# Output biases of a retention layer moved from GpSimd row additions into TensorE's accumulation, and a fourth key-value product in eight given to GpSimd

## The chip, the cores and the metric

The kernel runs on one core of one Trainium2 chip. The metric is device time in microseconds (us): 1203.74 us, the median of three runs of the kernel before (1203.45 to 1205.55). Engines are named as the profile names them: PE is TensorE, DVE is VectorE, ACT is ScalarE, POOL is GpSimd, SP is SyncE, which here only issues DMAs.

## The reference

Four blocks follow each other, each added to its input: a retention network of two layers (16 heads of 8 channels), a layer of experts with balanced assignment, an attention with a Laplacian weight, and a layer of experts with top-2 gates. The tokens are 4 x 1024, of 128 channels, all in float32. The change touches the first block alone, whose layer is, cut to its core:

```python
ln_x = layer_norm(x, ln1_g[i], ln1_b[i])
p = ln_x @ proj_w[i] + proj_b[i]
q, k, v, xo = jnp.split(p, 4, axis=-1)
scores = jnp.einsum('bhld,bhmd->bhlm', q, k) * D[None]      # D: decay gamma**(l-m)
ret = jnp.einsum('bhlm,bhmd->bhld', scores, v)
ret = ret * jax.nn.silu(xo)
ret = ret @ reto_w[i] + reto_b[i]
x = x + ret
h = layer_norm(x, ln2_g[i], ln2_b[i])
h = jax.nn.gelu(h @ ffn1_w[i] + ffn1_b[i], approximate=False) @ ffn2_w[i] + ffn2_b[i]
x = x + h
```

The biases in question are `reto_b` of the output projection and `ffn2_b` of the feed-forward layer, one row of 128 values per layer each.

## The kernel before

The tokens are 32 tiles of 128, handled in 8 groups of 4 tiles (512 tokens); with two layers that makes 16 passes k = 0 to 15 (`NK`). The retention is computed as a recurrence: for each of the 8 value channels dv of a head, the products key x value are scanned along the tokens with the head's decay (the state), and the state is multiplied by the query; PE adds up the eight keys of a head. One such step is T = 8k + dv. Four engines share it in a pipeline of 25 periods p of eight steps each; period p does the steps of pass k = p, and pieces of other passes beside them:

- DVE does the scan of every step (`scan_state`, L1345), the key-value product of the steps that are not POOL's (`key_value`, L1332, which reads the keys from PSUM), the two additions of a residual into R (`add_residual` L1361, `add_ffn` L1367), the gate (`gate_out`, L1352), and the statistics of the norms.
- POOL does the query product of every step (`query`, L1835), the key-value products of the steps in `ON_POOL` = (1, 4, 6) (L1826), the square roots of the norms once in a period (`root`, L1812 to L1818, four dependent small operations of which L1818 is the last), and it adds the two bias rows to R (`add_row`, L1839: `add_reto_b` in step 3, `add_ffn_b` in step 5). In passes 8 to 15 it also scales and shifts the final norm (L1852 and L1839 again), in periods 13 to 20.
- PE runs, in the order of its program within one period: the feed-forward output of pass p-4 (`ffn_out`, L744, 16 products), the transposes of the next input (L659), the sum over keys (`add_keys`, L722), the four projections of pass p+1 (`project`, L700) with the transposes for the feed-forward layer between the first and the second, the first two hidden products of pass p-3 (`hidden`, L712), the second sum over keys, the output projection of pass p-1 (`project_out`, L732), and the last two hidden products. A float32 product appears in the trace as two instructions.
- ACT writes the norms' results (L1038), copies the transposed inputs and the projections out of PSUM (L1046, L1053, L1076; the gate with Silu, ahead of which a table is loaded) and does the Gelu of the hidden products (L1082, with a table load too).
- SP copies the values of pass p+1 to all partitions of their head, by one DMA per dv (`replicate`, L568), once ACT has copied them.

Each engine has its own queue, in program order, and waits on counters; `after(n)` is the value that a counter has once item n is done. What the order of a period is stands in the loops `for p in range(PERIODS): for dv in range(HD)` of each engine, written out by hand. `ps_out` (one bank of PSUM, 512 float32 columns) takes the output projection, the feed-forward output and the scores of the experts in turn; the counters `res_done`, `y4_done` and `score_sb` tell that DVE has read each. With `reto_b_in` and `ffn_b_in` DVE knows that the bias is in R before it adds.

The four later blocks, from about 430 us on, aren't touched by the change.

## Time and profile before

| | before |
| --- | --- |
| median of 3 runs | 1203.74 us |
| the profiled execution's own time | 1203.99 us |
| its span, first to last instruction | 1201.9 us |
| busy in the span: PE, DVE, ACT, POOL | 719.6, 806.7, 537.3, 646.6 us |
| mean granted clock of TensorE | 0.819 |
| busy from 180 to 240 us: PE, DVE, ACT, POOL | 50.54, 51.98, 40.29, 59.30 of 60 us |

The profiled execution is 0.02% above the median, so the two can be set equal. A busy share over the whole span says little here, since the kernel is a row of blocks with different limits: the first one, up to some 420 us, holds all that the change touches, and it is read there in windows of its own. A row of the trace's list in order of time gives the start in us from the span's start, the length in us, the engine, the line, the operation, what it writes and reads, how many instructions are merged into it, and in brackets the idle time of the engine just before it with what ended it. The instructions of DVE and POOL overlap a little in such rows, so the cost of one is the distance between two starts.

### The profile page before, as it was taken

Reading aid. Unit: us, or ns where it says so; the run is one execution under the profiler, and the core shown is the slowest. Engines: PE = TensorE matmul, PEld = TensorE weight load, DVE = VectorE, ACT = ScalarE, POOL = GpSimd, SP = SyncE. Lnnn points to the kernel's source line nnn. Section 1 sums busy time; section 2 is a strip of 40 time slices with the busy share of each in tenths; the row PEclk is TensorE's granted clock in tenths of the full one; section 3 lists DMA queues with packets and bytes.
Section 4 is the critical chain, followed back from the end, with each engine's and each line's share of the span. In section 5 each row is a group of like instructions: output and inputs, shape, how many; then the busy total and the mean of one; then the engine's idle time right before and its main releaser. Section 6 shows DMA issues by size and latency. Waiting matters only on the chain.

```text
span 1201.9 us, 15751 instructions
## 1 busy us (share of the span) xinstructions
PE 719.6 (60%) x3925; PEld 480.0 (40%) x3925; DVE 806.7 (67%) x2298; ACT 537.3 (45%) x1169; POOL 646.6 (54%) x662
## 2 busy tenths in 40 slices
PE   2458888887767410000149836777678468878880
PEld 1124444434345300000127624555534247777770
DVE  2799898898853418888830167999945865444445
ACT  3346666666547500000024316777645225444444
POOL 1799999999965400000057732444421237777770
PEclk9679999999989555555559969999789559999995
DMA  3876564563320150000051120000011001111117
GB/s 100 210 158 142 124 152 108 135 138 82 71 79 18 35 140 0 0 0 0 0 170 53 51 77 1 1 1 1 1 38 33 1 16 46 50 48 50 48 49 218
DMA packets 68283, 79.52 MB, mean 66 GB/s; under 512 B 7521, under 2 KB 42721, under 8 KB 68225
## 3 DMA queue, kind: packets, MB, share of 16 engines
q1 hardware_dynamic: 61568, 65.21, 22.0%
q0 software_dynamic: 6656, 13.64, 3.5%
q8 instruction: 23, 0.38, 0.1%
q14 instruction: 36, 0.29, 0.1%
HBM read 31.71 MB, written 13.57 MB: 38 GB/s over the span
## 4 chain that ended last, share of the span: by engine, by line
issue 32%; POOL 30%; PE 17%; DVE 12%; ACT 5%; DMA 3%; POOLq 0%; SPq 0%; DVEq 0%; ACTq 0%
POOL x_rows L1941 5%; POOL top_d L1951 5%; DVE hid L1628 4%; POOL decays L1835 4%; POOL arena L1835 4%; POOL arena L1826 3%; POOL norm_rs L1814 3%; POOL R L1839 3%; PE ps L927 3%; PE ps L841 2%; PE ps L858 2%; DVE hid L1727 2%; PE ps L744 1%; PE ps L712 1%; PE ps L722 1%
## 5 line engine op out<-in xcount | busy, mean ns | idle before, releaser
L1884 POOL TENSOR_TENSOR xT<-dispatch,decays 128x512 f16<-128x512 f32 x2 | 2.1, 1046 | 182.9 <-DVE decays L1553 182.9
L806 PE MATMUL ps<-digits,count 128*128 128x16 f16 x56 | 10.9, 195 | 140.8 <-DVE xT L1492 140.8
L1941 POOL DMA_INDIRECT x_rows<-y_d,decays x72 | 77.5, 1076 | 30.8 <-issue 21.3
L1345 DVE TENSOR_TENSOR_SCAN decay_rows<-ps,decay_rows,arena 128x512 f32<-128x512 f32 x64 | 81.2, 1270 | 15.7 <-POOL arena L1826 15.1
L1038 ACT ACTIVATE xn<-R,norm_nb,norm_rs 128x128 f32<-128x128 f32 x160 | 64.8, 482 | 58.2 <-POOL norm_nb L1818 57.8
L1918 POOL TENSOR_TENSOR hid<-hid 128x512 f32<-128x512 f32 (+3 forms) x48 | 47.9, 997 | 78.3 <-DVE hid L1628 51.4
L1628 DVE RECIPROCAL hid<-hid 128x512 f32<-128x512 f32 (+3 forms) x32 | 83.2, 2619 | 7.8 <-ACT hid L1181 7.5
L1951 POOL DMA_INDIRECT top_d<-x_rows,decays x72 | 71.4, 992 | 29.7 <-issue 19.5
L1345 DVE TENSOR_TENSOR_SCAN decay_rows<-ps,arena 128x512 f32<-128x512 f32 x64 | 77.4, 1210 | 13.8 <-POOL arena L1826 13.8
L1233 ACT ACTIVATE hid<-ps,k_slots 128x128 f32<-128x128 f32 x288 | 81.7, 373 | 2.7 <-PE ps L986 2.7
L1835 POOL TENSOR_TENSOR arena<-decay_rows,q_quads 128x512 f32<-128x512 f32 x64 | 81.0, 1276 | 0.9 <-DVE decay_rows L1345 0.8
L1835 POOL TENSOR_TENSOR decays<-decay_rows,q_quads 128x512 f32<-128x512 f32 x64 | 81.4, 1275 | 0.0
L1124 ACT ACTIVATE xT<-xT 128x512 f16<-128x512 f16 x2 | 1.2, 621 | 178.8 <-POOL xT L1884 178.8
L986 PE MATMUL ps<-q_quads,moe_w 128*128 128x128 f32 x576 | 79.1, 282 | 2.1 <-ACT q_quads L1226 1.6
L995 PE MATMUL ps<-moe_w,hid 128*128 128x128 f32 x576 | 79.9, 282 | 0.3 <-ACT hid L1233 0.3
L712 PE MATMUL ps<-xT,ffn_w 128*128 128x512 f32 x128 | 67.1, 636 | 15.4 <-ACT x_rows L1076 13.9
L744 PE MATMUL ps<-ffn_w,hid 128*128 128x128 f32 x512 | 64.0, 286 | 20.0 <-ACT hid L1082 12.2
L744 PEld LDWEIGHTS ps<-ffn_w,hid 128*128 128x128 f32 x512 | 61.1, 199 | 33.2 <-ACT hid L1082 23.8
L986 PEld LDWEIGHTS ps<-q_quads,moe_w 128*128 128x128 f32 x576 | 72.6, 198 | 3.0 <-ACT hid L1233 2.3
L907 PE MATMUL ps<-R,hid 128*128 128x128 f32 x288 | 49.6, 317 | 36.6 <-POOL hid L1922 19.1
L995 PEld LDWEIGHTS ps<-moe_w,hid 128*128 128x128 f32 x576 | 70.8, 194 | 1.1 <-ACT hid L1233 0.5
L1332 DVE SCALAR_TENSOR_TENSOR arena<-psb,vectors,moe_w 128x512 f32<-128x512 f32 x80 | 58.1, 726 | 15.8 <-DMA moe_w<-v_sb 15.8
(281 smaller groups left out, 2029.5 us busy)
## 6 DMA issues: line engine op xcount, KB each, us to landing
moe_w<-v_sb SPq DMA_DIRECT2D x128, 256.0 KB, 4.9
X<-in_L_attn_x_dram SPq DMA_DIRECT2D x4, 512.0 KB, 6.0
moe_w<-in_L_ffn_w_dram SPq DMA_DIRECT2D x8, 256.0 KB, 4.8
moe_w<-in_L_ffn_w_dram SPq DMA_DIRECT2D x1, 2048.0 KB, 9.5
tokens_d<-xn SPq DMA_DIRECT2D x8, 256.0 KB, 2.3
decay_rows<-in_L_ffn_W_dram SPq DMA_DIRECT2D x1, 2048.0 KB, 10.2
R<-moe_d SPq DMA_DIRECT2D x4, 512.0 KB, 6.1
y_d<-xn SPq DMA_DIRECT2D x8, 256.0 KB, 2.3
```

The lines of the kernel that those rows point to most:

```text
L712: nc.tensor.matmul(ps_ring[(f + 1) % 2][:, :], ffn1_w[:, l, P * f:P * (f + 1)], xT[:, 1, :], start=True, stop=True).then_inc(h_ps, 1)
L744: m = nc.tensor.matmul(ps_out[:, P * j:P * (j + 1)], hid[:, k % 2, f, P * j:P * (j + 1)], ffn2_w[:, l, f, :], start=(f == 0), stop=(f == F ...
L986: m = nc.tensor.matmul(ps_bh[u][:, P * f:P * (f + 1)], w1_now[:, k, P * f:P * (f + 1)], block_xT[:, u, :], start=True, stop=True)
L995: m = nc.tensor.matmul(ps_by[u], rows512[:, u, P * f:P * (f + 1)], w2_now[:, k, P * f:P * (f + 1)], start=f == 0, stop=f == FF - 1)
L1038: a = nc.scalar.activation(dst[:, j, :], rows_of(src, k)[:, j, :], ACT.Identity, bias=norm_nb[:, u, c + j:c + j + 1], scale=norm_rs[:, u, ...
L1233: a = nc.scalar.activation(rows512[:, u, P * f:P * (f + 1)], ps_bh[u][:, P * f:P * (f + 1)], ACT.Relu, bias=b1_now[:, k, f:f + 1])
L1332: nc.vector.scalar_tensor_tensor(kv_ring[:, T % 4, :], ps_keys[k % 2], proj_bc[:, l, 1:2], v_rep[:, T % HD, :], ALU.add, ALU.mult).then_in ...
L1345: nc.vector.tensor_tensor_scan(state[:, dv, :], gamma_ps.to_broadcast([P, 512]), kv_ring[:, T % 4, :], state[:, dv, 511:512] if k % 2 else ...
L1628: nc.vector.reciprocal(recip_sb[:, i % 2, 0:n], z_sb[i % 3][:, 0:n]).then_inc(recip_ok, 1)
L1835: nc.gpsimd.tensor_tensor(qs_ring[T % 8], state[:, dv, :], q_sb[:, k % 2, :], ALU.mult).then_inc(qs_ok, 1)
L1941: nc.gpsimd.indirect_dma_start(out=block_x[:, b % 4, :], out_offset=None, in_=y_d, in_offset=bass.IndirectOffsetOnAxis(ap=token_of[:, b:b ...
L1951: nc.gpsimd.indirect_dma_start(out=top_d, out_offset=bass.IndirectOffsetOnAxis(ap=choice_of[:, b:b + 1], axis=0), in_=block_y[:, b % 4, :] ...
```

## The change

Both bias rows are no longer added by POOL. PE adds them in PSUM: a product whose weights are the first column of the identity, repeated over 128 columns, picks row 0 of the bias (the row stands in all 128 partitions) and writes it to all 512 columns of `ps_out`, as the start of the accumulation; the products proper then accumulate onto it. For the feed-forward output this product stands at the head of `ffn_out`, behind its waits. For the output projection it stands in a function of its own, `project_bias`, one step earlier than `project_out`, and takes over the waits for the bank. DVE's two additions wait for the norm that reads R instead of for the bias. `ON_POOL` becomes (1, 3, 5, 6), so POOL does four key-value products in eight and DVE four instead of five.

```diff
--- before.py
+++ after.py
@@ -31,7 +31,7 @@
 TOK = NT * P
 LAYERS = 2
 HEADS, HD = 16, 8
-ON_POOL = (1, 4, 6)
+ON_POOL = (1, 3, 5, 6)
 EPS = 1e-5
 NE = 8
 CAP = TOK // NE
@@ -356,9 +356,7 @@
         sum_ps = counter("sum_ps", "pe")
         ret_sb = counter("ret_sb", "dve")
         y_ps = counter("y_ps", "pe")
-        reto_b_in = counter("reto_b_in", "pool")
         res_done = counter("res_done", "dve")
-        ffn_b_in = counter("ffn_b_in", "pool")
         t4_ps = counter("t4_ps", "pe")
         t4_sb = counter("t4_sb", "act")
         h_ps = counter("h_ps", "pe")
@@ -723,14 +721,25 @@
                                          start=a == 0, stop=a == 1)
                 m.then_inc(sum_ps, 1)
 
+            first_row = ident[:, 0:1].to_broadcast([P, P])
+
+            def bias_out_rows(row):
+
+                nc.tensor.matmul(ps_out[:, :].rearrange("p (j n) -> p j n", j=4), first_row,
+                                 row.unsqueeze(1).to_broadcast([P, 4, P]), start=True, stop=False)
+
+            def project_bias(k):
+                pe.wait_ge(res_done, after(k - 1))
+                pe.wait_ge(y4_done, after(max(k - 3, -1)))
+                pe.wait_ge(score_sb, after(max(k - 8 - NG, -1)))
+                bias_out_rows(reto_b[:, k // NG, :])
+
             def project_out(k):
                 l = k // NG
                 pe.wait_ge(ret_sb, after(k))
-                pe.wait_ge(y4_done, after(max(k - 3, -1)))
-                pe.wait_ge(score_sb, after(max(k - 8 - NG, -1)))
                 for j in range(4):
                     m = nc.tensor.matmul(ps_out[:, P * j:P * (j + 1)], ret[:, k % 2, P * j:P * (j + 1)], reto_w[:, l, :],
-                                         start=True, stop=True)
+                                         start=False, stop=j == 3)
                 m.then_inc(y_ps, 1)
 
             def ffn_out(k):
@@ -739,10 +748,11 @@
                 pe.wait_ge(res_done, after(min(k + 2, NK - 1)))
                 pe.wait_ge(score_sb, after(max(k - 6 - NG, -1)))
                 pe.wait_ge(y4_done, after(k - 1))
+                bias_out_rows(ffn2_b[:, l, :])
                 for j in range(4):
                     for f in range(FF):
                         m = nc.tensor.matmul(ps_out[:, P * j:P * (j + 1)], hid[:, k % 2, f, P * j:P * (j + 1)],
-                                             ffn2_w[:, l, f, :], start=(f == 0), stop=(f == FF - 1))
+                                             ffn2_w[:, l, f, :], start=False, stop=j == 3 and f == FF - 1)
                 m.then_inc(y4_ps, 1)
 
             def scores(k):
@@ -777,6 +787,8 @@
                         scores(p - 9)
                     if dv == 5 and NG <= p - 8 < NK:
                         turn_score(p - 8)
+                    if dv == 5 and 0 <= p - 1 < NK:
+                        project_bias(p - 1)
                     if dv == 6 and 0 <= p - 1 < NK:
                         project_out(p - 1)
                     if dv >= 5 and 0 <= p - 3 < NK:
@@ -1356,13 +1368,13 @@
 
             def add_residual(k):
                 dve.wait_ge(y_ps, after(k))
-                dve.wait_ge(reto_b_in, after(k))
+                dve.wait_ge(normed, after(norm_list.index(("in", k))))
                 r = flat(rows_of(R, k))
                 nc.vector.tensor_tensor(r, r, ps_out[:, :], ALU.add).then_inc(res_done, 1)
 
             def add_ffn(k):
                 dve.wait_ge(y4_ps, after(k))
-                dve.wait_ge(ffn_b_in, after(k))
+                dve.wait_ge(normed, after(norm_list.index(("ffn", k))))
                 r = flat(rows_of(R, k))
                 nc.vector.tensor_tensor(r, r, ps_out[:, :], ALU.add).then_inc(y4_done, 1)
 
@@ -1838,14 +1850,6 @@
                 r = rows_of(R, k)
                 return nc.gpsimd.tensor_tensor(r, r, row.unsqueeze(1).to_broadcast([P, 4, P]), ALU.add)
 
-            def add_reto_b(k):
-                pool.wait_ge(normed, after(norm_list.index(("in", k))))
-                add_row(k, reto_b[:, k // NG, :]).then_inc(reto_b_in, 1)
-
-            def add_ffn_b(k):
-                pool.wait_ge(normed, after(norm_list.index(("ffn", k))))
-                add_row(k, ffn2_b[:, k // NG, :]).then_inc(ffn_b_in, 1)
-
             def scale_final(k):
                 pool.wait_ge(normed, after(norm_list.index(("fin", k - NG))))
                 r = rows_of(R, k)
@@ -1867,10 +1871,6 @@
                         key_value(T + 1)
                     if 0 <= T - 1 < HD * NK:
                         query(T - 1)
-                    if dv == 3 and p < NK:
-                        add_reto_b(p)
-                    if dv == 5 and 0 <= p - 3 < NK:
-                        add_ffn_b(p - 3)
                     if dv == 2 and NG <= p - 5 < NK:
                         scale_final(p - 5)
                     if dv == 4 and NG <= p - 5 < NK:
```

On PE, one period of the steady stretch, from the fourth projection to the next input's transposes; `ps<-reto_w,ret` is the output projection, `ps<-ffn_w,hid` the feed-forward output. Before:

```order
L700 MATMUL ps<-xT,proj_w 128x512 [waits proj_sb,in_T]
L712 MATMUL ps<-xT,ffn_w 128x512 [waits proj_sb,h_sb,ffn_T] x2
L722 MATMUL ps<-arena,small 32x512 [waits ret_sb,qs_ok]
L722 MATMUL ps<-arena,small 32x512 x3
L732 MATMUL ps<-reto_w,ret 128x128 [waits score_sb,y4_done,ret_sb]
L732 MATMUL ps<-reto_w,ret 128x128 x3
L712 MATMUL ps<-xT,ffn_w 128x512 [waits h_sb,ffn_T] x2
L744 MATMUL ps<-ffn_w,hid 128x128 [waits score_sb,y4_done,res_done,h_sb]
L744 MATMUL ps<-ffn_w,hid 128x128 x15
L659 MATMUL ps<-small,xn 128x128 [waits ffn_T,score_T,in_T,normed]
```

The same place in the changed kernel, whose line numbers differ (`ps<-repeated,small` is the bias product):

```order
L698 MATMUL ps<-xT,proj_w 128x512 [waits proj_sb,in_T]
L728 MATMUL ps<-repeated,small 128x512 [waits score_sb,y4_done,res_done]
L710 MATMUL ps<-xT,ffn_w 128x512 [waits proj_sb,h_sb,ffn_T] x2
L720 MATMUL ps<-arena,small 32x512 [waits ret_sb,qs_ok]
L720 MATMUL ps<-arena,small 32x512 x3
L741 MATMUL ps<-reto_w,ret 128x128 [waits ret_sb]
L741 MATMUL ps<-reto_w,ret 128x128 x3
L710 MATMUL ps<-xT,ffn_w 128x512 [waits h_sb,ffn_T] x2
L728 MATMUL ps<-repeated,small 128x512 [waits score_sb,y4_done,res_done,h_sb]
L754 MATMUL ps<-ffn_w,hid 128x128 x16
L657 MATMUL ps<-small,xn 128x128 [waits ffn_T,score_T,in_T,normed]
```

One bias product has come in ahead of the first two hidden products, with the waits for the bank that the output projection had; the other stands between the last two hidden products and the feed-forward output and has the latter's waits.

On POOL, the same stretch from the key-value product of step 1 (the counter `v_rep_in1` names the step) to the root of the norms. Before:

```order
L1826 TENSOR_TENSOR arena<-moe_w,k_slots 128x512 [waits scanned,proj_sb,v_rep_in1]
L1835 TENSOR_TENSOR decays<-decay_rows,q_quads 128x512 [waits sum_ps,proj_sb,scanned]
L1835 TENSOR_TENSOR arena<-decay_rows,q_quads 128x512 [waits sum_ps,proj_sb,scanned] x2
L1826 TENSOR_TENSOR arena<-moe_w,k_slots 128x512 [waits scanned,proj_sb,v_rep_in4]
L1835 TENSOR_TENSOR arena<-decay_rows,q_quads 128x512 [waits sum_ps,proj_sb,scanned]
L1839 TENSOR_TENSOR R<-R,repeated 128x512 [waits normed]
L1835 TENSOR_TENSOR arena<-decay_rows,q_quads 128x512 [waits sum_ps,proj_sb,scanned]
L1826 TENSOR_TENSOR arena<-moe_w,k_slots 128x512 [waits scanned,proj_sb,v_rep_in6]
L1835 TENSOR_TENSOR decays<-decay_rows,q_quads 128x512 [waits sum_ps,proj_sb,scanned]
L1839 TENSOR_TENSOR R<-R,repeated 128x512 [waits normed]
L1835 TENSOR_TENSOR decays<-decay_rows,q_quads 128x512 [waits sum_ps,proj_sb,scanned]
L1812 TENSOR_TENSOR norm_ve<-norm_mv,eps 128x8 [waits normed,norm_moments]
```

And in the changed kernel:

```order
L1838 TENSOR_TENSOR arena<-moe_w,k_slots 128x512 [waits scanned,proj_sb,v_rep_in1]
L1847 TENSOR_TENSOR decays<-decay_rows,q_quads 128x512 [waits sum_ps,proj_sb,scanned]
L1847 TENSOR_TENSOR arena<-decay_rows,q_quads 128x512 [waits sum_ps,proj_sb,scanned]
L1838 TENSOR_TENSOR arena<-moe_w,k_slots 128x512 [waits scanned,proj_sb,v_rep_in3]
L1847 TENSOR_TENSOR arena<-decay_rows,q_quads 128x512 [waits sum_ps,proj_sb,scanned] x2
L1838 TENSOR_TENSOR arena<-moe_w,k_slots 128x512 [waits scanned,proj_sb,v_rep_in5]
L1847 TENSOR_TENSOR arena<-decay_rows,q_quads 128x512 [waits sum_ps,proj_sb,scanned]
L1838 TENSOR_TENSOR arena<-moe_w,k_slots 128x512 [waits scanned,proj_sb,v_rep_in6]
L1847 TENSOR_TENSOR decays<-decay_rows,q_quads 128x512 [waits sum_ps,proj_sb,scanned] x2
L1824 TENSOR_TENSOR norm_ve<-norm_mv,eps 128x8 [waits normed,norm_moments]
```

Both additions of a row are gone, and the products of steps 3 and 5 have come in the place of that of step 4: 12 operations of 512 columns before the root become 11.

## Rows read from the trace of the kernel before

**Rows 1.** The profile's first part: busy time, share of the span, instructions.

```profile
PE 719.6 (60%) x3925; PEld 480.0 (40%) x3925; DVE 806.7 (67%) x2298; ACT 537.3 (45%) x1169; POOL 646.6 (54%) x662
```

**Rows 2.** Busy time by stretches: steady periods and tail; PEclk is the granted clock.

```profile
180.00:240.00 60.00, 50.54 (x273) 27.66 (x273) 51.98 (x104) 40.29 (x69) 59.30 (x56) 1.00 0.55 123
360.00:420.00 60.00, 34.17 (x187) 25.55 (x185) 24.37 (x135) 38.69 (x88) 31.56 (x34) 0.76 0.09 27
```

**Rows 3.** POOL in order of time, in one steady period.

```profile
206.47 1.28 POOL L1839 TENSOR_TENSOR R<-R,repeated 128x512 f32<-128x512 f32 x1
207.70 1.27 POOL L1835 TENSOR_TENSOR arena<-decay_rows,q_quads 128x512 f32<-128x512 f32 x1
...
213.83 0.22 POOL L1812 TENSOR_TENSOR norm_ve<-norm_mv,eps 128x8 f32<-128x8 f32 x1
...
216.29 1.27 POOL L1835 TENSOR_TENSOR decays<-decay_rows,q_quads 128x512 f32<-128x512 f32 x1
```

**Rows 4.** DVE in the same period: its longest wait, and a product.

```profile
200.41 1.28 DVE L1345 TENSOR_TENSOR_SCAN decay_rows<-ps,decay_rows,arena 128x512 f32<-128x512 f32 x1 [2.19 <-POOL arena L1826]
...
211.95 0.72 DVE L1332 SCALAR_TENSOR_TENSOR arena<-psb,vectors,moe_w 128x512 f32<-128x512 f32 x1
```

**Rows 5.** PE and one row of ACT in that period, in order of time.

```profile
201.65 1.07 PE L722 MATMUL ps<-decays,small 128*32 128x512 f32 x8 [0.79 <-POOL decays L1835]
203.60 0.60 PE L659 MATMUL ps<-small,xn 128*128 128x128 f32 x4
204.04 1.02 PE L700 MATMUL psb<-xT,proj_w 128*128 128x512 f32 x2
204.90 1.94 PE L700 MATMUL ps<-xT,proj_w 128*128 128x512 f32 x4
206.90 1.10 PE L712 MATMUL ps<-xT,ffn_w 128*128 128x512 f32 x2
207.38 1.28 ACT L1076 ACT_TABLE_LOAD   x1 [0.63 <-DVE ret L1352]
209.51 1.10 PE L712 MATMUL ps<-xT,ffn_w 128*128 128x512 f32 x2 [1.52 <-ACT x_rows L1076]
210.54 1.07 PE L722 MATMUL ps<-arena,small 128*32 128x512 f32 x8
215.19 3.84 PE L744 MATMUL ps<-ffn_w,hid 128*128 128x128 f32 x32 [0.78 <-ACT hid L1082]
218.86 0.60 PE L659 MATMUL ps<-small,xn 128*128 128x128 f32 x4
220.07 1.06 PE L722 MATMUL ps<-decays,small 128*32 128x512 f32 x8 [0.61 <-POOL decays L1835]
```

**Rows 6.** POOL's last operation of the root, ends of periods 2, 4, 11, 12, 15.

```profile
85.86 0.21 POOL L1818 TENSOR_TENSOR norm_nb<-zeros,norm_ms 128x12 f32<-128x12 f32 x1
...
124.02 0.21 POOL L1818 TENSOR_TENSOR norm_nb<-zeros,norm_ms 128x12 f32<-128x12 f32 x1
...
252.97 0.20 POOL L1818 TENSOR_TENSOR norm_nb<-zeros,norm_ms 128x8 f32<-128x8 f32 x1
272.06 0.21 POOL L1818 TENSOR_TENSOR norm_nb<-zeros,norm_ms 128x12 f32<-128x12 f32 x1
...
339.04 0.22 POOL L1818 TENSOR_TENSOR norm_nb<-zeros,norm_ms 128x16 f32<-128x16 f32 x1
```

**Rows 7.** PE and DVE in order of time, first and last periods of the tail.

```profile
338.38 6.49 PE L744 MATMUL ps<-ffn_w,hid 128*128 128x128 f32 x32 [5.86 <-issue]
...
350.93 3.54 PE L712 MATMUL ps<-xT,ffn_w 128*128 128x512 f32 x4
...
391.03 0.69 DVE L1367 TENSOR_TENSOR R<-R,ps 128x512 f32<-128x512 f32 x1 [9.39 <-PE ps L744]
```

**Rows 8.** The copies of the values: landing over all 128, one period's issue.

```profile
DMA to landing us min/median/max: 3.1/4.9/7.6
205.62 8.38 SPq L568 DMA_DIRECT2D moe_w<-v_sb  x8
```

## The prediction

> **What bounds the kernel now.** I read the busy times of the whole span first [rows 1]: DVE leads with 67%, POOL has 54%, and nothing is full. That is a mean over blocks, so I took the busy times by stretches next. In the steady part of the retention block POOL is busy 59.30 of 60 us, DVE 51.98, PE 50.54, at a granted clock of 1.00; in the tail, from 360 us on, no engine is near full and the clock is 0.76 on average [rows 2]. The change touches nothing else, so both stretches are weighed apart.
>
> The list in order of time says how full POOL is. Two starts of 512-column operations lie 1.23 us apart (206.47 to 207.70) [rows 3]. From the root of period 4 to that of period 11 a period is (252.97 - 124.02)/7 = 18.42 us [rows 6]. By the code it holds 8 queries, 3 key-value products and 2 bias rows, 13 x 1.23 = 16.0 us, and the root, from 213.83 to the next query at 216.29, 2.46 us [rows 3]. The sum is 18.45: POOL never rests, and sets the period. DVE waits 2.19 us for POOL's product of step 1 in each period [rows 4], so DVE isn't the bound.
>
> The order on PE has to be read as a ring, since PE also waits in every period. From one sum over keys (201.65) to the next (220.07) it is 18.42 us too [rows 5]. Two waits in it are for the POOL-paced engines. The sum over keys itself could have started when the four transposes had been issued, 0.44 us (203.60 to 204.04) after 218.86, at 219.30, and started at 220.07: 0.77 us of waiting for POOL. And ACT's Silu table load at 207.38 waited for DVE's gate; the fourth projection was finished at 206.84 (204.90 + 1.94), so it could have started at about 206.90, 0.48 us earlier, and the second hidden product at 209.51 with it. What is left, 18.42 - 0.77 - 0.48 = 17.17 us, is the ring of PE and ACT alone: this is the next bound, 1.25 us below POOL's.
>
> **The change part by part.**
>
> *POOL.* Two rows removed, one product added, each of the same shape and 1.23 us by [rows 3]: 18.42 - 1.23 = 17.19 us for the steady period. In periods 0 to 2 only one row is removed (the feed-forward row starts in period 3) and one product added: nothing. Periods 3 and 4 took (124.02 - 85.86)/2 = 19.08 us each, periods 5 to 11 (252.97 - 124.02)/7 = 18.42, period 12 19.09, and periods 13 to 15, with the final scale and shift on POOL, (339.04 - 272.06)/3 = 22.33 [rows 6]. POOL alone would give 1.23 in each of 13 periods, 16.0 us.
>
> *DVE.* One product fewer in a period. It is free time on an engine that waits for POOL 2.19 us already [rows 4]: worth nothing by itself, and it lets POOL have 1.23 us less work without DVE becoming late. I count 0.
>
> *PE, bias of the output projection.* A 512-column float32 product costs 0.86 us between starts (204.04 to 204.90) [rows 5]; the trace has none with a repeated column as weights, so the bounds are this 0.86 and the 1.03 of the hidden product that starts behind a wait (209.51 to 210.54); I take 0.86, since the shape is the same. It stands behind the fourth projection, where PE does one hidden product and then waits 1.52 us for ACT's gate. In the ring without POOL that wait is shorter: the second hidden product starts 2.13 us after the table load, at 206.90 + 2.13 = 209.03, and bias and first hidden product end at 206.90 + 0.86 + 1.0 = 208.76. So it is hidden by ACT's table load and Silu, with 0.27 us to spare: 0. Without that cover it would cost 0.86. Its waits are new to this place; the latest, for DVE's addition of the feed-forward output, is the row at step 3, and PE is at step 5, so it is long over.
>
> *PE, bias of the feed-forward output.* It stands behind the wait for the last Gelu, so the 0.78 us in which PE idles there [rows 5] don't cover it. All of 0.86 is on the ring: 17.17 + 0.86 = 18.03 us, above POOL's 17.19. The ring is the new bound of the steady periods.
>
> *The sum in periods 3 to 15.* Periods 3, 4 and 12 go to the larger of POOL's 19.08 - 1.23 = 17.85 and 18.03: 3 x 1.05 = 3.2 us gained. Periods 5 to 11: 7 x (18.42 - 18.03) = 2.7. Periods 13 to 15 stay with POOL, far above the ring: 3 x 1.23 = 3.7. Together 9.6 us.
>
> *The tail.* Periods 16 to 19 each still have a feed-forward output and no scans. DVE waits for it, 9.39 us the last time [rows 7], and the transposes, norms and Gelus of the next period follow on it, so what is put in front of it is paid in full. The first starts at 338.38 and takes 6.49 us [rows 7], where one in the steady part takes 3.84 [rows 5], so the clock is low in a part of it; the bias product costs 0.86 at the full clock and twice that, 1.7, at half. One such at a value between, 1.3, and three at 0.86. In period 16 the last `project_bias` stands ahead of the hidden products, which take 3.54 us for two there [rows 7], 1.77 each, half clock, and no Silu hides it: 1.3 again, between 0.86 and 1.77. POOL's rows in the tail are off the path, since its next root waits for DVE. Tail: 1.3 + 2.6 + 1.3 = 5.2 us lost (bounds 4.3 and 7.0).
>
> *Sum.* -9.6 + 5.2 = -4.4 us against the profiled execution's own 1203.99 (span 1201.9 and 2.1 around it), which is 0.25 above the median: 1199.6, less that 0.25, some **1199.4 us**. The blocks behind are left as they are.
>
> The Trainium skill's page "Perfetto Trace Analysis", section Identifying the Most-Contended Engine, would have the engine with the highest occupancy optimised first, and would judge TensorE by its weight loads rather than its busy time. By that rule PE has room (27.66 of 60 us in weight loads, [rows 2]) and only POOL's 59.30 counts, so all of 16.0 us would come. The ring above speaks against it: its parts are waits and latencies, which no busy share shows.
>
> **The rivals.**
>
> *POOL stays the bound.* This is what the Trainium skill's rule on the most-contended engine ("Perfetto Trace Analysis", named above) comes to.
>
> As a mechanism of this kernel: if the ring takes the second bias in too, the period is POOL's 17.19 (17.85 in periods 3, 4 and 12). For it: the ring was worked out from one period, with 1.25 us of slack against 0.86 added and POOL's 1.23 removed, so 0.8 decides. Against it: the Gelu ahead of the feed-forward output can't move. Time: 16.0 gained, 5.2 lost: 1203.74 - 10.8 = 1193 us.
>
> *The values' copies bind, and it comes to nothing.* When POOL and DVE run ahead of PE, the next pass's values are the last to arrive. They are issued at 205.62 and land 4.9 us later in the median, but up to 7.6 [rows 8], against 6.33 us to DVE's next use, its product at 211.95 [rows 4]. If they hold the period at 18.4, only periods 3, 4, 12 (3 x 0.68) and 13 to 15 (3.7) gain: 5.7 - 5.2 = 0.5, so 1203 us.
>
> *Slower: both bias products are on the ring.* If ACT's gate doesn't cover the first, or a product with a repeated column costs more than 0.86, the ring is 17.17 + 2 x 0.86 = 18.89 us, above POOL's old period. Then periods 3, 4, 12 gain 0.6 together, 5 to 11 lose 7 x 0.47 = 3.3, 13 to 15 gain 3.7, and the tail loses 5.2 to 7: 1203.74 + 4.2 to 6, about 1209 us. It decides from where 10 ring periods and the tail eat the rest: 57.2 + 128.9 - 10 r + 3.7 = 5.2, r = 18.46 us. For it: the cover has only 0.27 us to spare.
>
> **How the numbers follow.** I give the forecast 0.47, POOL as the bound 0.17, the copies 0.21, the slower case 0.15. About 0.2%, 2.4 us, is what a measurement of this kernel can tell from no change. The forecast's own spread (a ring 0.3 us off moves ten periods by 3 us) puts about a tenth of it within 0.2%: faster 0.43 + 0.17 = 0.60, same 0.04 + 0.21 = 0.25, slower 0.15. The range from 1192.5 to 1206 takes in POOL's case and the copies, and leaves out most of the slower one.
>
> **What would show it.** Right: root to root 18.0 us in periods 5 to 11 and some 21.1 in 13 to 15, small waits of POOL in each steady period where it had none, PE's sum over keys following the transposes without waiting for POOL, the first bias product inside the old wait of PE for ACT's gate, and feed-forward outputs 0.86 longer, with a tail from the last root of period 15 to the end of the block some 5 us longer. POOL case: root to root 17.2 and POOL without idle time. Copies: DVE's or POOL's product waiting for the DMA. Slower: second hidden product starting right behind the bias and the first, with a ring above 18.5. It is wrong in its ground if the later blocks move by more than 1 us.

## The result and the profile after

The changed kernel takes 1192.16 us, the median of four runs (1190.85 to 1193.43), against 1203.78 us for the kernel before; the ratio is 0.9894, 95% interval 0.9878 to 0.9911. The forecast was 1199.4 us with a range from 1192.5 to 1206, so the gain is 11.6 us instead of 4.4. The profiled execution took 1191.26 us, with a span of 1189.2. Its busy times and the same two stretches as in [rows 1, 2]:

```profile
PE 738.1 (62%) x3989; PEld 488.0 (41%) x3989; DVE 795.5 (67%) x2282; ACT 536.9 (45%) x1169; POOL 625.9 (53%) x646
```

```profile
180.00:240.00 60.00, 56.63 (x282) 30.23 (x281) 53.54 (x108) 40.11 (x66) 57.06 (x54) 1.00 0.53 119
360.00:420.00 60.00, 33.33 (x163) 25.75 (x161) 23.12 (x115) 31.74 (x70) 22.31 (x26) 0.64 0.09 27
```

PE has risen from 50.54 to 56.63 busy us in the steady stretch, and POOL has fallen from 59.30 to 57.06: it rests now. In the tail the mean clock is 0.64 instead of 0.76.

POOL's last operation of the root in periods 3, 4, 7, 8 and 9, and ACT's copies of the next pass's values in the same periods, from the list in order of time of the changed kernel (the first two pairs are periods 3 and 4):

```profile
103.04 0.21 POOL L1830 TENSOR_TENSOR norm_nb<-zeros,norm_ms 128x12 f32<-128x12 f32 x1
112.14 0.68 ACT L1088 ACTIVATE v_sb<-ps,vectors 128x512 f32<-128x512 f32 x1
120.88 0.21 POOL L1830 TENSOR_TENSOR norm_nb<-zeros,norm_ms 128x12 f32<-128x12 f32 x1
130.13 0.68 ACT L1088 ACTIVATE v_sb<-ps,vectors 128x512 f32<-128x512 f32 x1
...
172.43 0.20 POOL L1830 TENSOR_TENSOR norm_nb<-zeros,norm_ms 128x8 f32<-128x8 f32 x1
184.11 0.68 ACT L1088 ACTIVATE v_sb<-ps,vectors 128x512 f32<-128x512 f32 x1
...
189.60 0.20 POOL L1830 TENSOR_TENSOR norm_nb<-zeros,norm_ms 128x8 f32<-128x8 f32 x1
202.10 0.68 ACT L1088 ACTIVATE v_sb<-ps,vectors 128x512 f32<-128x512 f32 x1
207.64 0.20 POOL L1830 TENSOR_TENSOR norm_nb<-zeros,norm_ms 128x8 f32<-128x8 f32 x1
220.09 0.68 ACT L1088 ACTIVATE v_sb<-ps,vectors 128x512 f32<-128x512 f32 x1
```

This is the case in ten rows. The copies, which PE's projections pace, come every 17.99 us from the first pair on (130.13 - 112.14, 202.10 - 184.11, 220.09 - 202.10). The roots come every 17.2 us in periods 5 to 8 (189.60 - 172.43 = 17.17) and every 18.0 us after them (207.64 - 189.60 = 18.04). The distance from root to copy grows from 9.1 us to 12.5 and then stands still. PE was at its own pace all along; POOL ran ahead of it until the end of period 8.

Where the time went, by the roots of [rows 6] and their counterparts; the stretch that is called the first block here ends with the write of `keys_d` to memory, which already belongs to the routing of the second block:

| stretch | before | after | gained | forecast |
| --- | --- | --- | --- | --- |
| start to the root of period 2 | 85.86 | 85.23 | 0.6 | 0 |
| periods 3 and 4 | 38.16 | 35.65 | 2.5 | 2.1 |
| periods 5 to 8 | 73.69 | 68.72 | 5.0 | 1.6 |
| periods 9 to 11 | 55.26 | 54.03 | 1.2 | 1.2 |
| period 12 | 19.09 | 19.29 | -0.2 | 1.1 |
| periods 13 to 15 | 66.98 | 61.98 | 5.0 | 3.7 |
| root of period 15 to the block's end | 91.55 | 95.65 | -4.1 | -5.2 |
| the rest, to the end of the span | 771.31 | 768.65 | 2.7 | 0 |

The first block gained 10.0 us. The rest is unchanged code; it is the three later blocks of the reference's four, though the text ahead of the prediction counts four of them. In the profiled executions of the twelve further kernels, which don't touch it either, it took 768.66 to 770.81 us. The changed kernel's 768.65 lies at the lower end of that spread and the 771.31 of the kernel before 0.5 us above its upper end. So most of the 2.7 us is what such profiles differ by anyway; whether anything of it is systematic stays open.

### The profile page after: what moved, and what is told of

The parts are those of the page before. It is cut to its first block, busy times and chain, and to the rows that moved or that the text cites. A ratio compares the mean times of both kernels' runs of the same rounds, so it can differ in the third digit from the quotient of the medians.

```text
span 1189.2 us, 15845 instructions
## 1 busy us (share of the span) xinstructions
PE 738.1 (62%) x3989; PEld 488.0 (41%) x3989; DVE 795.5 (67%) x2282; ACT 536.9 (45%) x1169; POOL 625.9 (53%) x646
## 4 chain that ended last, share of the span: by engine, by line
issue 30%; PE 28%; POOL 18%; DVE 13%; ACT 7%; DMA 4%; SPq 0%; DVEq 0%; POOLq 0%; ACTq 0%
POOL top_d L1951 5%; POOL x_rows L1941 5%; DVE hid L1640 4%; PE ps L754 4%; PE ps L710 3%; PE ps L939 3%; PE ps L853 3%; PE ps L720 2%; PE ps L870 2%; PE ps L698 2%; DVE hid L1739 2%; POOL decays L1847 2%; POOL arena L1838 2%; DMA x_rows<-y_d,decays 1%; POOL norm_rs L1826 1%
## 5 line engine op out<-in xcount | busy, mean ns | idle before, releaser
L818 PE MATMUL ps<-digits,count 128*128 128x16 f16 x56 | 10.9, 194 | 141.0 <-DVE xT L1504 141.0
L1838 POOL TENSOR_TENSOR arena<-moe_w,k_slots 128x512 f32<-128x512 f32 x64 | 81.4, 1272 | 12.5 <-DMA moe_w<-v_sb 12.5
L1951 POOL DMA_INDIRECT top_d<-x_rows,decays x72 | 71.4, 992 | 28.7 <-issue 18.9
L919 PE MATMUL ps<-R,hid 128*128 128x128 f32 x288 | 46.8, 304 | 40.9 <-POOL hid L1918 21.0
L1238 ACT ACTIVATE q_quads<-ps 128x128 f32<-128x128 f32 x72 | 20.0, 277 | 107.4 <-PE ps L990 107.4
L818 PEld LDWEIGHTS ps<-digits,count 128*128 128x128 f16 x56 | 5.8, 104 | 146.3 <-DVE xT L1504 146.3
```

The lines of the kernel that those rows point to most:

```text
L1838: nc.gpsimd.tensor_tensor(kv_ring[:, T % 4, :], v_rep[:, T % HD, :], k_sb[:, k % 2, :], ALU.mult).then_inc(kv_pool, 1)
L1951: nc.gpsimd.indirect_dma_start(out=top_d, out_offset=bass.IndirectOffsetOnAxis(ap=choice_of[:, b:b + 1], axis=0), in_=block_y[:, b % 4, :] ...
```

## The experiments

Two theories on the steady periods stood against each other. **A, a reserve:** a slower ring holds nobody up until PE has fallen behind POOL by all the slack between them. **B:** periods 9 to 11 are bound by something in those periods. A third, **C, a lock,** is on the end of the block: DVE's additions of R to X, whose two operands are both in the engines' memory, and POOL's operations shut each other out.

### The feed-forward bias ahead of the wait for the Gelu

```diff
-                pe.wait_ge(h_sb, after(4 * k + 3))
                 pe.wait_ge(res_done, after(min(k + 2, NK - 1)))
                 pe.wait_ge(score_sb, after(max(k - 6 - NG, -1)))
                 pe.wait_ge(y4_done, after(k - 1))
                 bias_out_rows(ffn2_b[:, l, :])
+                pe.wait_ge(h_sb, after(4 * k + 3))
```

> The changed kernel with one edit: the bias product of the feed-forward output stands ahead of the wait for the last Gelu, in the 0.78 us that PE idles there. Theory A (a reserve): the ring of PE and ACT, 18.0 us a period with the bias, held nobody up in periods 3 to 8 of the changed kernel, because PE could fall behind POOL by some 4 us before the copies of the values came late; from period 9 on it set the pace. Then the ring falls to 17.2 here, PE never falls behind, and periods 5 to 11 all take 17.2 us from root to root (18.0 before in 9 to 11): 2.5 us from these, 1 to 1.5 from period 12, and 0.8 in each of three tail periods, together some 6 us below the changed kernel, about 1186 us. Rival B (the slower periods 9 to 11 come from something in those periods, such as other transfers beside the values' copies): they stay at 18.0, and only the tail gains, about 1190 us.

Measured: 1187.81 us (1184.33 to 1188.55), ratio to before 0.9859 (0.9836 to 0.9881). Roots of periods 4, 8 and 11, with two of ACT's copies of the values between them, in order of time:

```profile
120.58 0.21 POOL L1830 TENSOR_TENSOR norm_nb<-zeros,norm_ms 128x12 f32<-128x12 f32 x1
...
189.37 0.20 POOL L1830 TENSOR_TENSOR norm_nb<-zeros,norm_ms 128x8 f32<-128x8 f32 x1
...
214.22 0.68 ACT L1088 ACTIVATE v_sb<-ps,vectors 128x512 f32<-128x512 f32 x1
...
231.35 0.68 ACT L1088 ACTIVATE v_sb<-ps,vectors 128x512 f32<-128x512 f32 x1
...
240.94 0.20 POOL L1830 TENSOR_TENSOR norm_nb<-zeros,norm_ms 128x8 f32<-128x8 f32 x1
```

(240.94 - 189.37)/3 = 17.19 us: periods 9 to 11 are as fast as those before. The copies themselves come 17.13 us apart (231.35 - 214.22), so the ring alone is as short as that, and the values' copy stays 7.6 to 8.0 us behind the root. B falls in this run: the same transfers run in these periods, and nothing slows. The edit moves one product by one wait. Up to the root of period 12 this kernel is 4.1 us ahead of the changed one. The tail gained only 0.1 us (95.52 against 95.65), where 0.8 in each of three periods was expected; what stood in its way is told at the lock below.

### The output bias where nothing covers it, and a doubled feed-forward bias

```diff
-                    if dv == 5 and 0 <= p - 1 < NK:
-                        project_bias(p - 1)
                     if dv == 6 and 0 <= p - 1 < NK:
+                        project_bias(p - 1)
                         project_out(p - 1)
```

> The changed kernel with one edit: the bias product of the output projection stands directly ahead of the output projection, where nothing covers it. Both theories have a ring of 18.0 + 0.86 = 18.9 us. Theory A (a reserve): PE falls behind by 1.1 us in periods 3 and 4 and by 1.7 in each after, so the pace of 17.2 ends about period 6 or 7 instead of 8, and from then on a period takes 18.9: some 2 x 1.7 + 4 x 0.9 = 7 us above the changed kernel, about 1199 us. Rival B (periods 9 to 11 alone are bound by the ring): periods 5 to 8 stay at 17.2, and 9 to 12 take 18.9, 3.5 us above, about 1195.5 us. In the step of the tail where the product stood ahead of the hidden products, up to 1 us may come back under either.

```diff
                 pe.wait_ge(y4_done, after(k - 1))
+                nc.tensor.matmul(ps_out[:, :].rearrange("p (j n) -> p j n", j=4), first_row,
+                                 ffn2_b[:, l, :].unsqueeze(1).to_broadcast([P, 4, P]), start=True, stop=True)
                 bias_out_rows(ffn2_b[:, l, :])
```

> The changed kernel with the bias product of the feed-forward output issued twice (the first is overwritten). It doubles the suspected cost, on the ring and in the tail. Theory A (a reserve): ring 18.9 us, the pace of 17.2 ends by period 6 or 7, 7 us more there, and 0.9 to 1.7 us more for each of four outputs in the tail, 4 to 6 us: 11 to 13 above the changed kernel, about 1204 us. Rival B: 3.5 in periods 9 to 12 and the tail, about 1200 us.

Measured: 1199.98 us (ratio 0.9972, 0.9961 to 0.9982) and 1201.2 us (0.9982, 0.9967 to 0.9996). The roots of periods 5 to 8 of the one with the late bias, and the first product of DVE in the steady periods that waits for a transfer of values:

```profile
138.28 0.21 POOL L1829 TENSOR_TENSOR norm_nb<-zeros,norm_ms 128x8 f32<-128x8 f32 x1
...
153.41 0.75 DVE L1343 SCALAR_TENSOR_TENSOR arena<-psb,vectors,moe_w 128x512 f32<-128x512 f32 x1 [0.52 <-DMA moe_w<-v_sb]
...
155.49 0.21 POOL L1829 TENSOR_TENSOR norm_nb<-zeros,norm_ms 128x8 f32<-128x8 f32 x1
173.95 0.20 POOL L1829 TENSOR_TENSOR norm_nb<-zeros,norm_ms 128x8 f32<-128x8 f32 x1
...
192.75 0.20 POOL L1829 TENSOR_TENSOR norm_nb<-zeros,norm_ms 128x8 f32<-128x8 f32 x1
```

The wait of 0.52 us for the values lies in period 6; in the changed kernel the first such wait is in period 7 (0.26 us). Period 6 takes 17.2 us, period 7 already 18.5, periods 8 to 11 18.8 to 18.9. With the doubled product the pace breaks one period earlier still (18.60 in period 6). With the ring 0.9 us longer the reserve lasts two to three periods less, as A says; B had periods 5 to 8 untouched. Time alone would not have told them apart for the doubled product (1201.2, with 1204 and 1200 expected); the roots do. It fell short of the 1204 in the tail, which is 1.5 us longer than in the changed kernel (97.11 against 95.65) and not 4 to 6. The copies also price the output bias: with the late one they come 18.85 us apart, against 17.99 with it covered by the Silu, so uncovered it costs the ring 0.86.

### The biases alone, with three products on POOL

```diff
-ON_POOL = (1, 3, 5, 6)
+ON_POOL = (1, 4, 6)
```

> The changed kernel with the old split of the key-value products, three of eight on POOL: the biases alone are moved. POOL has 11 operations of 512 columns in a steady period, 15.9 to 16.0 us, and DVE with five products about 16.6. Theory A (a reserve): the faster pace only uses up the reserve sooner; where POOL ends period 11 is set by the ring, so the same within 1 us as the changed kernel; a period takes 16.6 to 17 up to about period 6 and 18.0 after. Periods 13 to 15, paced by POOL, take about 1 us less each: 1188 to 1192 us. Rival B: every period up to 8 gains 0.5 us more, and the time is 1186 to 1188 us. The rival on the fourth product (that it is what lets DVE keep up): the time rises above the changed kernel's 1192.

Measured: 1191.23 us (ratio 0.9895, 0.9873 to 0.9916). Period 5 takes 16.1 us, period 6 17.1, and from period 7 on they take 18.17 and 17.82 in turn, 18.0 in the mean. POOL's root of period 11 is at 242.48, against 243.63 in the changed kernel: POOL has 1.23 us less to do in each of 12 periods, 14.8 us, and got 1.2 of it. A holds: how far POOL comes is set by the ring. So with the feed-forward bias where it is, the fourth product on POOL bought nothing that can be told.

### The fourth product alone

```diff
-ON_POOL = (1, 4, 6)
+ON_POOL = (1, 3, 5, 6)
```

> The kernel before with only the second part of the change: four key-value products on POOL, both bias rows still there. POOL has 14 operations of 512 columns in a steady period: 18.42 + 1.23 = 19.65 us, DVE waits more, PE's ring of 17.2 is far below. Expected: periods 5 to 11 at 19.6 us, one more product in each of 16 periods, 19.7 us: about 1223 us. Rival (DVE's shorter period counts for something): less than 15 us more.

Measured: 1220.25 us (ratio 1.0125, 1.011 to 1.014). Root to root is (267.20 - 149.34)/6 = 19.64 us in periods 6 to 11, as forecast, 1.22 above [rows 6]. The block ends 18.9 us later (449.51 against 430.59), near the 19.7 expected. The profiled span is 17.4 us longer (1219.3 against 1201.9), since the later blocks are 1.5 shorter, within their spread; the median is 15.7 us above that of the runs of before on the same chip (1204.56). The rest lies between executions of one kernel and stays open.

### The output bias alone

Three products on POOL, `project_bias` as in the change, the feed-forward rows added by POOL as before (the counter and the start of the accumulation, which go with it, are cut):

```diff
-                bias_out_rows(ffn2_b[:, l, :])
+                    if dv == 5 and 0 <= p - 3 < NK:
+                        add_ffn_b(p - 3)
```

> Only the output projection's bias on PE (the covered place), the feed-forward bias on POOL as before, three products on POOL. POOL has 12 operations: 17.2 us, DVE about 16.6, the ring of PE and ACT 17.2 without the second bias. Expected: 17.2 from root to root in periods 5 to 11 with no falling behind (values' copy stays about 8 to 9 us behind the root), 16.6 to 17 in periods 0 to 2, some 21.0 in 13 to 15, and no bias in the tail's outputs. About 16 to 17 us less than before up to the root of period 15 and a tail 0 to 2 us longer: 1187 us. If the first bias product were not hidden, the ring would be 18.0 and the copy would trail more with every period.

Measured: 1186.38 us (ratio 0.9853, 0.9832 to 0.9873). Periods 5 to 11 take 17.2 us, with the copy 7.7 to 7.9 us behind the root. This one bias, at the covered place, is worth more than the whole change (1192.16): it doesn't lengthen the ring (3.5 us less up to the root of period 15), and its tail has no feed-forward bias products (3.0 us less, 92.61 against 95.65).

### An idle product in the kernel before

```diff
                 pe.wait_ge(y4_done, after(k - 1))
+                nc.tensor.matmul(ps_out[:, :].rearrange("p (j n) -> p j n", j=4), ident[:, 0:1].to_broadcast([P, P]),
+                                 ffn2_b[:, l, :].unsqueeze(1).to_broadcast([P, 4, P]), start=True, stop=True)
```

> The kernel before with a bias product added ahead of each feed-forward output, whose result is overwritten; POOL still adds the rows. It prices the product on PE alone. Ring of PE and ACT 17.2 + 0.86 = 18.0, under POOL's 18.4: both theories expect root to root unchanged at 18.4 in periods 5 to 11 and no growth of the distance from root to the values' copy beyond 8 us. The tail from the root of period 15 on shows the product's price there: 0.86 at the full clock, 1.7 at half, times four, 3.4 to 6 us more than 91.6. About 1208 us.

Measured: 1208.28 us (ratio 1.0048, 1.0026 to 1.007). Roots 18.42 us apart, the copy 7.2 to 7.5 us behind: at POOL's old pace PE had room for the product in every steady period. What it costs is in the tail, where 3.4 to 6 us were expected. The profiled execution shows only 2.1 us more there (93.62 against 91.55). It is also the fastest of the six runs, which lie from 1205.08 to 1211.55 us, so the price in the median isn't shown by it; and in it the addition to X of period 15 took 1.58 us instead of 4.08, so two things are mixed.

### The lock at the end of the block

From the lists in order of time: DVE's addition to X in period 15 and the first operation of the root in periods 15 and 14, of the kernel before, and then the addition and the root of period 14 in the changed kernel:

```profile
331.25 4.08 DVE L1377 TENSOR_TENSOR X<-X,R 128x512 f32<-128x512 f32 x1
...
334.69 0.73 POOL L1812 TENSOR_TENSOR norm_ve<-norm_mv,eps 128x16 f32<-128x16 f32 x1
...
312.69 0.72 POOL L1812 TENSOR_TENSOR norm_ve<-norm_mv,eps 128x12 f32<-128x12 f32 x1
```

```profile
318.00 1.00 DVE L1389 TENSOR_TENSOR X<-X,R 128x512 f32<-128x512 f32 x1
...
300.59 0.22 POOL L1824 TENSOR_TENSOR norm_ve<-norm_mv,eps 128x12 f32<-128x12 f32 x1
```

The addition takes 0.66 to 0.73 us elsewhere in this kernel. The 4.08 us end at 335.33. POOL runs one operation of 512 columns after the other from before 331.25 up to 334.73; then the addition gets in, and it is the root's small operation, usually 0.22 us, that takes 0.73 beside it. The Trainium skill's page "SBUF — State Buffer", section Who interferes with whom, says that a VectorE instruction with two inputs in SBUF contends with a GpSimd instruction that reads SBUF, that the shared ports are an exclusive lock, and that the order of issue decides who blocks. The trace agrees, and goes further: the addition waited out three of POOL's operations, which follow each other without a gap. With the fourth product alone it waited out five:

```profile
348.25 5.97 DVE L1377 TENSOR_TENSOR X<-X,R 128x512 f32<-128x512 f32 x1
```

In the row the wait stands as length, not as idle time.

```diff
-                    if dv == 6 and NG <= p - 7 < NK:
-                        add_feat(p - 7 - NG)
                     if T < HD * NK:
                         scan_state(T)
                     if dv == 7 and 0 <= p - 1 < NK:
                         add_residual(p - 1)
+                    if dv == 7 and NG <= p - 7 < NK:
+                        add_feat(p - 7 - NG)
```

In the kernel before, this edit moves the addition to X behind the last scan and the residual of its period:

> The kernel before with one edit: DVE's addition to X of the finished normalised rows (two operands in the engines' memory) stands at the end of a period, behind the last scan and the residual, instead of ahead of the scan of step 6. Theory C (a lock): in period 15 that addition took 4.08 us in the kernel before and 1.00 in the changed one, where the usual is 0.66, because POOL's operations follow each other without a gap until the norms' root; the scans, the residual and the feed-forward output of period 16 came 3 us late, on a PE that had idled down to half clock. Then the addition is 0.7 to 1.0 us here, and from the root of period 14 to that of 16 it takes 2.5 to 4 us less than the 38.8 of before: about 1200.5 us. Rival: the long addition is a flaw of the record or hidden, and period 16 is shorter in the changed kernel for another reason; then 1203.5 us.

Measured: 1203.23 us, ratio 0.9999 (0.9985 to 1.0014). In order of time, what the edit moved:

```profile
332.96 0.66 DVE L1361 TENSOR_TENSOR R<-R,ps 128x512 f32<-128x512 f32 x1
333.54 1.15 DVE L1377 TENSOR_TENSOR X<-X,R 128x512 f32<-128x512 f32 x1
...
334.65 3.84 PE L744 MATMUL ps<-ffn_w,hid 128*128 128x128 f32 x32 [0.78 <-ACT hid L1082]
```

The mechanism is right: 1.15 us instead of 4.08, the feed-forward output starts at 334.65 instead of 338.38 and runs at the full clock, 3.84 us instead of 6.49, and period 16 takes 12.7 us instead of 15.9. The gain is not: periods 17 and 18 take 17.85 and 15.34 instead of 16.39 and 12.82, and the block ends at the same time. There the granted clock is lower (0.66 from 360 to 370 us, against 1.00 before), and the same eight hidden products take longer, first in the kernel before and then in this one:

```profile
366.96 3.85 PE L712 MATMUL ps<-xT,ffn_w 128*128 128x512 f32 x8
```

```profile
365.05 5.96 PE L712 MATMUL ps<-xT,ffn_w 128*128 128x512 f32 x8
```

So 3 us saved ahead of the tail were given back inside it, 2.1 of them in these products, where PE had the lower clock; that the clock alone takes them all back was not separated by a run. The same edit in the kernel with the early bias:

> The changed kernel with two edits: the feed-forward bias product ahead of the wait for the last Gelu, and DVE's addition to X at the end of a period. With the first alone the addition took 3.52 us in period 15 and the feed-forward output of period 16 waited 2.98 us for DVE's residual. Theory C: 0.7 to 1.0 us instead, and periods 15 and 16 together take 34.5 to 36 us instead of 38.6: about 1184.5 us, below both kernels. Rival: no change from 1187.8.

Measured: 1182.53 us (1182.37 to 1183.13; ratio 0.9831, 0.9812 to 0.985), 5.3 us below the early bias alone; the addition is 0.68 us and periods 15 and 16 take 33.5 together instead of 38.6. Here the gain stayed for the larger part: the block ends 4.2 us earlier. What the early bias had cost at this place shows in its own rows, kernel with the early bias alone:

```profile
313.89 3.52 DVE L1389 TENSOR_TENSOR X<-X,R 128x512 f32<-128x512 f32 x1
...
320.42 2.08 PE L728 MATMUL ps<-repeated,small 128*128 128x512 f32 x2 [2.98 <-DVE R L1373]
```

The addition took 3.5 us there, PE stood 2.98 us for the residual behind it, and the product ran at half clock (granted clock 0.50 over its row, 2.08 us, against 1.02 at the full one). In the ten kernels that have the addition at its old place it takes from 1.00 to 5.97 us in period 15. I read this as depending on where DVE arrives between POOL's operations, so that any shift of the schedule redraws it; no run varied that alone.

### The tail

```diff
-                bias_out_rows(ffn2_b[:, l, :])
+                if k < 12:
+                    bias_out_rows(ffn2_b[:, l, :])
```

with POOL's row addition back for passes 12 to 15, in step 5 of periods 15 to 18 (not in the cut shown):

> The changed kernel, but POOL adds the feed-forward bias of the last four passes (12 to 15), whose rows fall in periods 15 to 18. Theory: the tail's loss of 4.1 us (95.65 against 91.55) is PE's bias products in it. Then the tail, from the root of period 15, is 2.6 to 4 us shorter and period 15 is up to 1.2 longer for POOL's row: about 1189.5 us. Rival: the tail's loss comes from PE's clock alone (0.64 mean from 360 to 420 us against 0.76) and stays: 1193 us.

Measured: 1190.0 us (ratio 0.9895, 0.9876 to 0.9915). The tail takes 90.69 instead of 95.65 us, and period 15 23.07 instead of 21.37; from the root of period 14 on that is 3.3 us less in the profiled execution. The medians differ by 2.2 us, but the ratios to the kernel before (0.9895 and 0.9894) don't tell the two kernels apart, so the reading rests on the profiles. The last feed-forward output of the changed kernel, and of this one:

```profile
376.26 1.12 PE L728 MATMUL ps<-repeated,small 128*128 128x512 f32 x2 [1.17 <-ACT hid L1094]
377.22 3.73 PE L754 MATMUL ps<-ffn_w,hid 128*128 128x128 f32 x32
```

```profile
373.76 3.84 PE L757 MATMUL ps<-ffn_w,hid 128*128 128x128 f32 x32 [1.01 <-ACT hid L1098]
```

The bias product takes 0.96 us between starts and the rest 0.11 less, 0.85 net. So the products are a part of the tail's loss, as forecast. They aren't all of it: the eight hidden products of period 17 take 6.15 us in the changed kernel, against 3.85 in the kernel before, at a granted clock of 0.84 over that period instead of 1.00.

```profile
351.75 6.15 PE L710 MATMUL ps<-xT,ffn_w 128*128 128x512 f32 x8
```

### Both together, with three products

Early feed-forward bias, the later addition to X, and `ON_POOL` = (1, 4, 6):

> The changed kernel with both biases on PE, the feed-forward one ahead of the wait for the last Gelu, the addition to X at the end of a period, and three products on POOL. POOL 15.9, DVE 16.6, ring 17.2: the ring sets the steady pace, as POOL did with four products, so periods 5 to 11 gain nothing but the start, periods 0 to 2 gain 0.5 each and 13 to 15 about 1 each: 4 us below the 1182.5 of the same kernel with four products, about 1178.5 us. Rival (the fourth product on POOL is worth something once the ring is short): 1182 us or more.

Measured: 1178.28 us (1176.66 to 1180.79; ratio 0.9782, 0.9767 to 0.9797). It beats both kernels of the comparison, and the same kernel with four products by 4.3 us. PE is busy 58.63 and DVE 57.14 of 60 us in its steady part:

```profile
180.00:240.00 60.00, 58.63 (x283) 30.79 (x282) 57.14 (x113) 43.48 (x70) 55.32 (x54) 1.00 0.65 145
```

Its addition to X takes 0.68 us in period 15, and yet PE waits for the residual and runs the bias product at half clock, as it did with the lock. So that wait isn't the lock's alone:

```profile
312.29 2.08 PE L728 MATMUL ps<-repeated,small 128*128 128x512 f32 x2 [3.00 <-DVE R L1373]
```

And with the tail's feed-forward biases on POOL as well:

> As early_feat_three, with the feed-forward bias of the last four passes added by POOL. The tail's feed-forward outputs lose their bias products, 2.5 to 3.5 us, and period 15 gets a POOL operation, up to 1.2 us: about 1176.5 us. Rival (the tail's price is gone already, since the product now lies in PE's wait for the Gelu, 1.17 us there): no gain, or a loss of 1 us.

Measured: 1178.52 us (ratio 0.9781, 0.9768 to 0.9795): no gain that can be told, as the rival has it, whose reason is that the early product has its cover in the tail too. The rows bear that out for the last three outputs: PE waits up to 0.31 us for the Gelu behind the product, and 1.01 to 1.26 us without it. The first output has no such cover, and in the profile the block ends 2.5 us earlier (406.16 against 408.64), with the later blocks 1.6 longer. Whether that is a gain stays open.

## Why the prediction was wrong

**The ring was right.** 17.17 us before and 18.03 with the bias were worked out; the copies come 17.99 us apart, and with the bias in the Gelu's wait 17.13, with the roots at POOL's pace of 17.19. The Silu covers the output bias: the second hidden product starts 0.34 us after the first had ended,

```profile
203.86 1.02 PE L728 MATMUL ps<-repeated,small 128*128 128x512 f32 x2
203.95 1.28 ACT L1088 ACT_TABLE_LOAD   x1
...
204.71 1.02 PE L710 MATMUL ps<-xT,ffn_w 128*128 128x512 f32 x2
...
206.08 1.10 PE L710 MATMUL ps<-xT,ffn_w 128*128 128x512 f32 x2 [0.34 <-ACT x_rows L1088]
```

against the 0.27 worked out. POOL's own pace, worked out as 17.19, was 17.17 in periods 6 to 8.

**The step that failed** is "Periods 3, 4 and 12 go to the larger of" the two paces and "Periods 5 to 11: 7 x (18.42 - 18.03)". The larger pace holds only once the faster engine has used up the slack between the two. In the kernel before, that slack was in the rows: the sum over keys waited 0.77 us for POOL [rows 5], the values' copies came 1.4 us ahead of their use (6.33 less 4.9, [rows 4, 8]), and DVE waited 2.19 us for POOL [rows 4], 4.4 us in all, as an estimate made after the result. At 0.8 us a period that lasts five periods, and the measured distance from root to copy grew by 0.8 us in each of periods 5 to 8 (9.25, 10.0, 10.9, 11.7, 12.5). The reserve can also be read from copy to next root. In the kernel before that is 11.2 us:

```profile
204.92 0.68 ACT L1076 ACTIVATE v_sb<-ps,vectors 128x512 f32<-128x512 f32 x1
...
216.13 0.20 POOL L1818 TENSOR_TENSOR norm_nb<-zeros,norm_ms 128x8 f32<-128x8 f32 x1
```

In the changed kernel it falls by 0.8 us a period, from 8.7 us (120.88 - 112.14) to 5.5 (189.60 - 184.11), and stays there up to period 11. It is 5.5 as well in both kernels with the ring 0.9 us longer, whose pace is another, and 5.8 to 6.0 with three products on POOL. So I read this as the shortest way from copy to root. By this measure 5.2 to 5.7 us lay between the kernel before and that bound, of which the changed kernel had 3.2 left when the ring began to fall behind: enough for the four periods 5 to 8. Those are four of the seven for which the forecast had the slower pace. The prediction used this very slack as a rival ("The values' copies bind"), as if it made things slower at once; the slack behind it is what let POOL run free. Its end looks as that rival said, DVE waiting for the copies by 0.2 to 0.5 us:

```profile
187.94 0.75 DVE L1344 SCALAR_TENSOR_TENSOR arena<-psb,vectors,moe_w 128x512 f32<-128x512 f32 x1 [0.48 <-DMA moe_w<-v_sb]
```

**The reserve is given back.** Period 12 was put at 18.03 and took 19.29: POOL has a longer root in it (on 128x12) and waited 1.3 us for DVE besides (0.41, 0.26 and 0.64), while PE went on at 17.99, so the distance shrank to 11.1 us, and then to 8.8.

**Periods 13 to 15** gained 5.0 instead of 3.7. 1.23 us each were POOL's operation, as forecast; about 0.5 each were the lock on the root's first operation (0.72 to 0.76 before, 0.21 to 0.22 after), which the prediction didn't have, though the 4.08 us stood in the trace.

**The tail** was put at -5.2 and took -4.1, just outside the bounds of 4.3 and 7.0 (the terms as they stand add up to 6.1 at most, not 7.0). That it came so near is in part luck. The products were rightly in the sum, as the run that takes them away shows. But period 16 took 3.1 us less than before (12.84 against 15.90), where the kernel before had the long addition ahead of it, and periods 17 to 19 took 7.2 us more together, of which the bias products are 2.6 and longer hidden products 3.1 (6.15 against 3.85 and 6.04 against 5.29 us), in periods with a lower granted clock. The prediction had neither the one nor the other, and the two nearly cancel.

**The start,** put at 0, gained 0.6, mostly spread: the root of period 2 is at 85.2 to 85.9 us in the three profiles with the first kernel's operations up to there, and at 84.8 to 85.4 in six with the changed one's.

**POOL as the bound,** the rival at 0.17 and 1193 us, came nearest in time, and for periods 3 to 8 in mechanism too. For 9 to 12 it is wrong, and pulling the biases over without the fourth product shows that nothing more was to be had from POOL. By the Trainium skill's rule on the most-contended engine ("Perfetto Trace Analysis", Identifying the Most-Contended Engine), which has the engine with the highest occupancy optimised first, POOL came first; the trace agrees up to period 8 and no further, and POOL's 59.30 of 60 us gave no sign of the ring behind it.

**The later blocks.** The prediction called itself wrong in its ground if they moved by more than 1 us. They moved by 2.7 in this pair of profiles. Twelve kernels that leave them alone spread over 2.1 us, so 1 us was too narrow a sign, and the rows above show the cause in the first block.

Sum: 0.6 + 0.4 (periods 3 and 4) + 3.4 (5 to 8) - 1.3 (12) + 1.3 (13 to 15) + 1.1 (tail) is, before rounding, 5.6 us above the forecast's 4.4 for the block; the remaining 1.6 of the 11.6 lie outside it, within what the rest of the kernel and single executions spread.

## What to carry to other kernels

When one engine is relieved, work out the next ring of waits, and then ask how much slack lies between it and the engines it feeds, and how many periods there are: a ring that is x longer than the pace costs nothing for (slack / x) periods, and x in every period after them. A product that is put in front of a wait instead of behind it can be free: here one moved line was worth 4 us, and the place of the bias mattered more than its existence. After a bound has moved, test the older trade-offs again: the fourth product on POOL, part of the change, was worth nothing and then cost 4 us.

## What the runs showed of the hardware

A DVE addition of 512 columns with both inputs in SBUF took 0.66 us alone and up to 5.97 us beside POOL operations that follow each other without a gap, and stretched a small POOL operation from 0.22 to 0.73 us when it got in first. A float32 product of 512 columns with a repeated column as weights costs as much as any other of its shape, 0.85 us between starts behind a running product (203.86 to the next at 204.71) and 0.96 behind a wait; at half clock (granted 0.50) its row is 1.9 to 2.1 us long, against 1.0 to 1.1. And in the tail of one kernel 3 us saved ahead of it came back in periods at a lower granted clock, so that the block ended when it did before; that the clock is the whole cause isn't shown.
